# A two-layer graph network: sixteen groups of scatters moved beside the last node stage

## The edit

The edges are handed over in reversed order, so that destinations fall. The steps of `edge_phase_1` are written out without loops; six node groups are taken a step in place of four and five, so that the node branch ends at step 34; and GpSimd reads its indices from the kept arrays directly. The scatters of groups 0 to 32 stay in the steps, those of 33 to 35 follow after the last gather, and those of the other 13 groups (26 pairs) are issued in `final_phase` from sums held in SBUF (`hold`). A small table `need` is worked out: for each block of 1,024 nodes, the last pair of scatters that has a destination at or above the block's first node, plus one; the load of the block waits until so many pairs have landed. In `final_phase` GpSimd no longer adds: ACT makes count times shift, DVE makes the product and both sums, and ACT issues the stores. The diff, cut (the removed lines of `edge_phase_1` are in the listing above):

```diff
+LIVE, DRAIN = 33, 3
+HELD = EG - LIVE - 2
+SCATTER_ORDER = tuple(range(LIVE + DRAIN)) + (EG - 2, EG - 1) + tuple(range(LIVE + DRAIN, EG - 2))
+PAIRS = 2 * EG
+NB = NG // 2
+BLOCK = 2 * W
+assert sorted(SCATTER_ORDER) == list(range(EG))
+def tot_of(k, g):
+    if g < LIVE or g >= EG - 2:
+        return k.tot[:, g % 2, :, :]
+    i = g - LIVE
+    return k.hold[:, i * G * C1:(i + 1) * G * C1].rearrange("p (t c) -> p t c", c=C1)
+def scatter_pair(pool, k, aggrows, at):
+    g, pair = SCATTER_ORDER[at // 2], at % 2
+    if at:
+        for u in range(2):
+            pool.wait_ge(k.scattered[u], 16 * at)
+        settle_waits(pool, k.pool_mark)
+    for u in range(2):
+        j = 2 * pair + u
+        pool.indirect_dma_start(out=aggrows, out_offset=bass.IndirectOffsetOnAxis(ap=k.scatter_row[:, g * G + j:g * G + j + 1], axis=0),
+                                in_=tot_of(k, g)[:, j, :], in_offset=None, compute_op=ALU.add).then_inc(k.scattered[u], 16)
...
+        dst_kept = k.hold[:, 0:ET]
+        pair_max = k.hold[:, 6 * W:6 * W + PAIRS]
+        begin = k.hold[0:PAIRS, 7 * W:7 * W + NB]
...
+        V = 6
+        U_END = -(-(NG + 1) // V)
+        BN_AT = U_END
+        Y_AT = BN_AT + 1
+        STEPS = EG + 4
+        assert Y_AT * V + NG <= (LIVE + 3) * V
...
+                def gather(g, j):
+                    s = g % 4
+                    if j == 0 and g >= 4:
+                        pool.wait_ge(s_made, done(g - 4))
+                        pool.wait_ge(d_made, done(g - 4))
                         settle_waits(pool, k.pool_mark)
+                    for to, got, row in ((hs, hs_in, k.src_row), (hd, hd_in, k.dst_row)):
                         pool.indirect_dma_start(out=to[:, s, j, :], out_offset=None, in_=hrows,
+                                                in_offset=bass.IndirectOffsetOnAxis(ap=row[:, g * G + j:g * G + j + 1], axis=0)).then_inc(got[s], 16)
+                for t in range(EG):
                     for half in range(2):
+                        for j in (2 * half, 2 * half + 1):
+                            gather(t, j)
+                        if 0 <= t - 4 < LIVE:
+                            if half == 0:
+                                pool.wait_ge(tot_out, done(t - 4))
+                            scatter_pair(pool, k, aggrows, 2 * (t - 4) + half)
+                for g in range(LIVE, LIVE + DRAIN):
+                    for pair in range(2):
+                        scatter_pair(pool, k, aggrows, 2 * g + pair)
...
+                V_.scalar_tensor_tensor(dst_kept, k.dst_f[:, :], float(NODES), k.dst_f[:, :], ALU.is_lt, ALU.mult).then_inc(need_dve, 1)
+                dve.wait_ge(need_dve, 1)
+                n = 0
+                for first, end in ((0, LIVE + DRAIN), (EG - 2, EG), (LIVE + DRAIN, EG - 2)):
+                    some = dst_kept[:, first * G:end * G].rearrange("p (k u) -> p k u", u=2)
+                    last = V_.tensor_tensor(pair_max[:, n:n + 2 * (end - first)], some[:, :, 0], some[:, :, 1], ALU.max)
+                    n += 2 * (end - first)
+                last.then_inc(need_dve, 1)
+                dve.wait_ge(tables_made, 2)
+                V_.tensor_copy(turn[:, :], turn_i[:, :])
+                V_.tensor_copy(begin, begin_i[:, :])
+                dve.wait_ge(need_pe, 1)
+                V_.reduce_max(top[:, :], ps_n[0][0:PAIRS, 0:P], AX.X).then_inc(need_dve, 1)
+                dve.wait_ge(need_dve, 3)
+                V_.tensor_scalar(begin, begin, top[:, :], turn[:, :], ALU.is_le, ALU.mult).then_inc(need_dve, 1)
+                dve.wait_ge(need_pe, 2)
+                V_.reduce_max(last_turn[:, :], ps_d[0:NB, 0:PAIRS], AX.X).then_inc(need_dve, 1)
+                dve.wait_ge(need_pe, 3)
+                V_.tensor_scalar(k.need[:, :], ps_ef[0:1, 0:NB], 1.0, None, ALU.add).then_inc(need_dve, 1)
...
+                        if 2 <= g < LIVE:
+                            for u in range(2):
+                                act.wait_ge(k.scattered[u], 16 * 2 * (g - 1))
+                        if g >= EG - 2:
+                            for u in range(2):
+                                act.wait_ge(k.scattered[u], 16 * 2 * LIVE)
+                        if g == LIVE:
+                            act.wait_ge(sum_made, done(NG - 1))
+                        A.copy(tot_of(k, g), ps_tot[:, :, :]).then_inc(tot_out, 1)
...
+                def node(t, v):
+                    u = u_at(t, v, 1)
                     if u is not None:
                         pe.wait_ge(hT_out, done(u))
+                        if u >= 1:
+                            pe.wait_ge(uT_made, done(u - 1))
+                        T.matmul(ps_u, k.w_node[:, :], h1T[:, u % 2, :], start=True, stop=True).then_inc(u_made, 1)
+                    u = u_at(t, v)
+                    if u is not None:
+                        pe.wait_ge(h1_in[u % 4], landed(u // 4))
+                        if u >= 1:
+                            pe.wait_ge(hT_out, done(u - 1))
+                        for j in range(G):
+                            last = T.transpose(ps_hT[:, j * P:(j + 1) * P], node_in[:, u % 4, j * C:(j + 1) * C], k.ident[:, :])
+                        last.then_inc(hT_made, 1)
+                    y = y_at(t, v)
                     if y is not None:
+                        pe.wait_ge(uT_in[y % 4], landed(y // 4))
+                        if y >= 2:
+                            pe.wait_ge(y_made, done(y - 2))
                         for j in range(G):
+                            last = T.matmul(ps_n[y % 2][:, j * C:(j + 1) * C], node_in[0:C1, y % 4, j * P:(j + 1) * P], w_out[:, :],
                                             start=True, stop=True)
                         last.then_inc(sum_made, 1)
...
 def final_phase(nc, d, k):
     with Phase(nc, "f") as ph:
-        agg = ph.sb("agg", [P, 8, G, C1])
-        y = ph.sb("y", [P, 8, G, C])
+        D = 4
+        agg = ph.sb("agg", [P, D, 2 * G, C1])
+        term = ph.sb("shift_term", [P, 2, G, C])
         st = ph.sb("stats", [C, 2])
         tmp = ph.sb("tmp", [C, C])
...
             def _(sp):
-                def step(t):
-                    if t.live(6) and t.slot(6, 8) % 2:
-                        g, s = t.group(6), t.slot(6, 8)
-                        sp.wait_ge(y_made, done(g))
-                        sp.dma_start(d["out"][:, tiles(g - 1, 2 * G), :], y[:, s - 1:s + 1, :, :].rearrange("p a t c -> p (a t) c")).then_inc(y_out[s // 2], 16)
-                    if t.live(0) and t.slot(0, 8) % 2 == 0:
-                        g, s = t.group(0), t.slot(0, 8)
-                        sp.wait_ge(sum_made, ago(g + 1, 8))
-                        sp.dma_start(agg[:, s:s + 2, :, :].rearrange("p a t c -> p (a t) c"), d["agg1"][:, tiles(g, 2 * G), :]).then_inc(agg_in[s // 2], 16)
-                steps(sp, step)
-                for s in range(4):
-                    sp.wait_ge(y_out[s], landed(-(-(NG // 2 - s) // 4)))
+                for q in range(NB):
+                    if q >= D:
+                        sp.wait_ge(y_made, 2 * (q - D) + 2)
+                    turns = sp.value_load(k.need[0:1, q:q + 1], min_val=1, max_val=PAIRS + 1)
+                    sp.wait_ge(k.pairs_done, turns)
+                    sp.dma_start(agg[:, q % D, :, :], d["agg1"][:, tiles(2 * q, 2 * G), :]).then_inc(agg_in[q % D], 16)
+                sp.wait_ge(stored, 16 * NB)
...
-                ph.prime(pool)
-                for out in y_out:
-                    pool.sem_inc(out, 16)
-                def step(t):
-                    if t.live(4):
-                        g, s = t.group(4), t.slot(4, 8)
-                        pool.wait_ge(shifts_made, done(g))
-                        pool.wait_ge(scaled, done(g))
-                        pool.tensor_tensor(y[:, s, :, :], y[:, s, :, :], agg[:, s, :, 0:C], ALU.add).then_inc(sum_made, 1)
-                steps(pool, step)
+                before = 2 * (LIVE + DRAIN)
+                for at in range(before, PAIRS):
+                    scatter_pair(pool, k, aggrows, at)
+                    pool.sem_inc(k.pairs_done, 1 + at if at == before else 1)
+                for u in range(2):
+                    pool.wait_ge(k.scattered[u], 16 * PAIRS)
+                pool.sem_inc(k.pairs_done, 1)
...
-                def step(t):
-                    if t.live(5):
-                        g, s = t.group(5), t.slot(5, 8)
-                        dve.wait_ge(sum_made, done(g))
-                        V.tensor_tensor(y[:, s, :, :], y[:, s, :, :], k.R[:, tiles(g), :], ALU.add).then_inc(y_made, 1)
-                    if t.live(3):
-                        g, s = t.group(3), t.slot(3, 8)
-                        dve.wait_ge(agg_in[s // 2], landed(t.turn(3, 8)))
-                        V.tensor_tensor(agg[:, s, :, 0:C], agg[:, s, :, 0:C], a_rows, ALU.mult).then_inc(scaled, 1)
-                steps(dve, step)
+                for g in range(NG + 2):
+                    if g < NG:
```

(133 more changed lines are left out.)

309 lines of the change are left out of this document (144 added, 165 removed).

## The computation

```python
dst = jnp.minimum((50000 * jax.random.uniform(key, (25000,)) ** 2.0).astype(jnp.int32), 49999)
o = jnp.argsort(dst, stable=True); src, dst = src[o], dst[o]
...
def mlp(h, W, b, gamma, beta):
    h = relu(h @ W + b)
    mu, var = mean(h, axis=0), variance(h, axis=0)
    return gamma * (h - mu) * rsqrt(var + 1e-5) + beta
# layer 1
h = maximum(layernorm(x), 0)
node_feat = mlp(h, W_node, b_node, g_node, beta_node)
edge_feat = mlp(edge_attr_4, W_edge, b_edge, g_edge, beta_edge)
message = mlp(concatenate([h[src], h[dst], edge_feat], 1), W_msg, b_msg, g_msg, beta_msg)
x = x + segment_sum(message, dst) + node_feat
```

## Baseline

| what | value |
|---|---|
| median time | 2083.47 us |
| profiled execution, its time | 2089.31 us |
| its span | 2086.8 us |
| share busy: PE, DVE, ACT, POOL | 69%, 51%, 33%, 76% |
| scatters of layer 1 (L911) | 196, mean 1607 ns |
| gathers of layer 1 (L899) | 2 x 196, mean 985 and 965 ns |
| POOL busy in 1200 to 1250 us, and in 1600 to 1650 us | 39.63 us, 39.79 us |
| PE busy in the same two stretches | 41.53 us, 44.58 us |
| granted TensorE clock in them | 0.80, 0.79 |
| DVE, ACT, POOL busy in 1950 to 2000 us | 50.00, 33.86, 33.35 us |
| DMA share and rate in 1950 to 2000 us | 0.73, 237 GB/s |
| first load of the final stage is issued | at 1915.26 us |

### Profiler output for the unedited kernel

The page is one execution under the profiler, slowest core; times in us unless marked ns, Lnnn a source line. Parts: engine busy times, 40 slices in busy tenths (PEclk is TensorE's granted clock), DMA queues, the critical chain, the costliest instruction groups (busy, mean ns, idle before and its releaser), DMA issues. The chain is left out here.

```text
span 2086.8 us, 32965 instructions
## 1 busy us (share of the span) xinstructions
PE 1436.2 (69%) x7262; PEld 1103.9 (53%) x7262; DVE 1060.9 (51%) x4111; ACT 678.4 (33%) x1671; POOL 1577.2 (76%) x1387
## 2 busy tenths in 40 slices
PE   2876666677666179999598888878698889961000
PEld 1655555555555146665366655556687778851000
DVE  3455555454554179999444443343222222212999
ACT  1222222222222059999433222222111111112665
POOL 4488888888886579998577877777777777764666
PEclk9999999999755589999688988887767786765555
DMA  8744444444443257676366656654455554423776
GB/s 316 228 96 94 95 85 93 93 93 94 95 95 65 17 178 229 226 227 214 121 169 141 149 131 138 138 139 87 99 106 105 105 105 98 91 34 70 236 237 213
DMA packets 195305, 278.89 MB, mean 134 GB/s; under 512 B 81798, under 2 KB 119686, under 8 KB 195246
## 3 DMA queue, kind: packets, MB, share of 16 engines
q1 hardware_dynamic: 119982, 229.88, 35.1%
q0 software_dynamic: 75264, 48.33, 19.2%
HBM read 162.03 MB, written 116.05 MB: 133 GB/s over the span
## 5 line engine op out<-in xcount | busy, mean ns | idle before, releaser
L337 POOL DMA_INDIRECT agg<-e_tot,e_scatter_idx x196 | 313.8, 1601 | 110.8 <-issue 58.8
L911 POOL DMA_INDIRECT agg<-e_tot,e_scatter_idx x196 | 315.0, 1607 | 81.9 <-issue 56.4
L323 POOL DMA_INDIRECT e_xs<-in_x,e_gather_idx x196 | 223.5, 1140 | 74.9 <-issue 58.9
L505 PE MATMUL e_ps_pre<-layer_w_e,e_eaT 97*128 97x96 f32 x392 | 129.3, 434 | 207.0 <-ACT e_h L470 180.2
L899 POOL DMA_INDIRECT e_h_src<-h,e_gather_idx x196 | 193.0, 985 | 60.5 <-issue 56.0
L899 POOL DMA_INDIRECT e_h_dst<-h,e_gather_idx x196 | 189.2, 965 | 59.7 <-issue 53.0
L505 PEld LDWEIGHTS e_ps_pre<-layer_w_e,e_eaT 97*128 97x128 f32 x392 | 104.9, 328 | 220.9 <-ACT e_h L470 167.0
L522 PEld LDWEIGHTS e_ps_tot<-e_msg,e_same_dst 128*128 128x128 f32 x784 | 171.0, 330 | 75.6 <-issue 71.7
L522 PE MATMUL e_ps_tot<-e_msg,e_same_dst 128*128 128x96 f32 x784 | 182.5, 427 | 3.7 <-DVE e_same_dst L411 3.7
L420 DVE COPY e_scatter_idx<-all_scatter_row 128x4 int32 (+1 forms) x49 | 8.3, 170 | 295.3 <-DMA agg<-e_tot,e_scatter_idx 295.3
L1238 POOL TENSOR_TENSOR f_y<-f_y,f_agg 128x384 f32<-128x384 f32 x98 | 108.9, 1111 | 62.7 <-DVE f_agg L1282 44.8
(11 more groups left out here) (148 smaller groups left out, 3593.0 us busy)
## 6 DMA issues: line engine op xcount, KB each, us to landing
e_dst_row<-in_dst_row SPq DMA_DIRECT2D x98, 256.0 KB, 3.4
agg<-n_zero SPq DMA_DIRECT2D x49, 388.0 KB, 3.1
f_agg<-agg SPq DMA_DIRECT2D x49, 388.0 KB, 3.4
agg<-e_zero SPq DMA_DIRECT2D x36, 524.0 KB, 9.0
all_x<-in_x SPq DMA_DIRECT2D x49, 384.0 KB, 3.4
n_agg<-agg SPq DMA_DIRECT2D x98, 192.0 KB, 2.6
h<-n_h SPq DMA_DIRECT2D x98, 192.0 KB, 1.9
e_node_in<-h SPq DMA_DIRECT2D x98, 192.0 KB, 4.3
```

The lines of the kernel that those rows point to most:

```text
L323: pool.indirect_dma_start(out=xs[:, s, j, :], out_offset=None, in_=xrows, in_offset=bass.IndirectOffsetOnAxis(ap=gidx[:, s, j:j + 1], axis ...
L337: pool.indirect_dma_start(out=aggrows, out_offset=bass.IndirectOffsetOnAxis(ap=sidx[:, t.slot(6), j:j + 1], axis=0), in_=tot[:, t.slot(6), ...
L505: T.matmul(ps_pre[s][:, j, :], eaT[:, s, j * P:(j + 1) * P], k.w_e0[:, :], start=True, stop=False)
L911: pool.indirect_dma_start(out=aggrows, out_offset=bass.IndirectOffsetOnAxis(ap=sidx[:, t.slot(4), j:j + 1], axis=0), in_=tot[:, t.slot(4), ...
```

## Forecast, written ahead of the run

GpSimd, making descriptors without a pause, was taken to bound layer 1's edge stage. 2083 + 55 (lone scatters) + 53 (TensorE's steps) - 15 (final stage) - 5 (index-copy waits) = 2171 us, range 2120 to 2220.

## On the chip

New time over old: 1.1025, so slower.

The changed kernel takes 2295.31 us (median of 4 runs, 2281.83 to 2305.02) against 2081.59 us before (2077.54 to 2083.55): a ratio of 1.1025, with a 95% interval of 1.0952 to 1.1098. That is 214 us slower. The profiled execution has a span of 2302.1 us, against 2086.8 before.

The account below looks back on a forecast made before the run.

Parts of the forecast that it names:

- the scatters that run alone: Layer 1's scatters: 24 more pairs run alone (32 instead of 8), 55 us more on GpSimd's path.
- no overlap with the final stage: Final stage of layer 1: no load starts before the last scatter has landed; only the small setup, 4 us, is hidden.
- a shorter final stage: Final stage: three VectorE operations of 0.55 us come to the same 1.64 a group; setup and fewer handovers give -15 us.
- the terms for TensorE: Layer 1's edge stage: +35 us in 17 steps with six node groups, some 8 in sum steps, 10 in gather-only steps.
- the sixth sum: Sum steps: 1.3 us more of TensorE in each, adding some 8 us in all.
- The statistics steps: Edge stage: two more node groups make TensorE's step 18.7 us, 20 with waits; over 17 steps +35 us.
- the gather-only steps: Edge-stage steps with gathers only: TensorE, not the 10.2 us of gathers, may set the pace; +10 us.
- 24 x 2.3: Lone scatters: 24 more pairs at 2.3 us extra each, from 6.2 us alone against 3.8 in a step; 55 us.
- 588 descriptors: GpSimd's work in layer 1's edge stage: the change removes none of the 588.
- the way to the other side: Final stage: if loads need not wait, most of 160 us of scatters run under it, about 2030 us; faster 0.07.
- waits on index copies: Waits on index copies that go away with the change: a saving of about 5 us.

## Afterwards

### Why the prediction was wrong in size

The forecast was 2171 us, slower by 88; measured were 2295 us, slower by 214. The direction and three terms held (the scatters that run alone, no overlap with the final stage, a shorter final stage), and the terms for TensorE were far too small.

**Main cause.** With six node groups a step the edge stage of layer 1 follows TensorE and no longer GpSimd, and in the sum steps TensorE runs at the 1.2 GHz level nearly throughout: busy in 336.49 of 350 us at a granted clock of 0.51, where the kernel before had 299.38 us at 0.72. Its work makes the step 24.7 us, against GpSimd's 17.8. In the trace this costs 102.5 us in sum steps 20 to 35, and 84 us in the first 18 steps (41.7 at the start, 42.2 after it); 188.4 us in all up to step 37. With five groups in the sum steps alone, and four of the scatter pairs back in the steps with it, the kernel took 2233.57 us in place of 2295.31. With four and five groups put back, and 20 of the 32 lone scatter pairs back in the steps, it took 2129.45. With three more matmuls added to each sum step the step grew by 5.2 us, as it should if TensorE bounds it.

**The failed step: TensorE's step was priced at an average clock.** The prediction read TensorE's busy time, 14.8 us of a step of 17.8, from a stretch with a mean clock of 0.80. For the sixth sum it added 1.3 us a step, which stays under GpSimd's 17.8 also from the 15.9 us that a sum stretch at 0.79 shows, and gave 8 us in all, without a working; it measured +102.5 us. The larger part is not the sixth group. With five groups a sum step TensorE needed 21.3 us of each step of 21.8 at a clock of 0.53, where the kernel before needed 15.7 us for the same work at 0.75; the sixth group brought it to 23.7. The kernel before could hold 17.8 us because its clock came back within each step (0.50 from 1601 to 1607 us, 1.00 from 1608 to 1617, 0.50 again from 1618 to 1624); after the change it stayed at 0.50 from 1601 to 1671 us. The forecast took it for granted that the clock would stay as it was. The Trainium skill states on its page "TensorE: Matmul & The Clock Gate", section "Part 1: The HAM clock gate", that the low clock is the default and that activity releases it. By that rule a TensorE with so little idle time should be at 2.4 GHz; here it was busy 96% of the time at 0.51, so the trace disagrees, and the measurement decides.

**The statistics steps** were given +35 us and cost 84. About half of that (41.7 us) was not in the sum at all: at the start TensorE works off six node groups a step, busy in 86.95 of 103 us at a mean clock of 0.57, while GpSimd waits for it, 12.91 and 32.61 us. With four groups a step but the steps still without loops, this start was 11.4 us longer than before, so some 30 of the 41.7 us go with the pace; what makes the other 11.4 is open. The rest, 42.2 us over 13 steps, is a step of 21.2 us where 20 were forecast over 17 steps. Here it is not the clock (0.86, against 0.88 before) but the two more node groups and their inputs: TensorE was busy 18.3 us a step, where the forecast had 18.7, and waited 33.1 us in these steps for the loads of node inputs.

**Lone scatters** (32 pairs, 26 of them in the final stage, in place of 8) were given +55 us, with +10 for the gather-only steps; the stretch from step 37 to the last scatter grew by 54.7 us. A lone pair took 5.87 us where 6.2 were taken, and the gather-only steps 10.8 us. (The forecast's 24 x 2.3 should have been 24 x 2.4 = 58 us, and its 588 descriptors are 588 indirect DMAs.)

**No overlap** was right: the first load came at 2153.32 us, after the last scatter at 2149.96. The first block, node 0 upwards, needs every pair. But the way to the other side that the prediction named, 2030 us if the loads need not wait, does not exist either. With the held scatters sent to a table that nobody reads and the loads let through, the kernel took 2280.7 us, and from its last gather to its end 338.9 us in place of 340.3: while VectorE was busy in 90.00 of 90 us, one scatter's descriptors took 98.45 us instead of 1.56, and three scatters came out in 134 us. So letting the loads through by itself is worth 1.4 us in the traces; the rest of the 15 us between 2280.7 and 2295.31 lies ahead of that point, and is less than the changed kernel's own runs differ by (2281.83 to 2305.02).

**The final stage** was given -15 us and gave -22.7 (171.5 to 148.8 us): VectorE's product fell from 1279 to 550 ns without GpSimd's additions beside it, and its operations start 0.47 us apart (107 in 50 us), where the forecast took 0.55. The 5 us more for waits on index copies were not there to be saved: GpSimd had waited 0.3 us for them in the kernel before, and steps 18 to 20, which GpSimd sets in both, took 36.3 us against 36.5.

**What stays open.** Why the clock comes back in the kernel before and not after the change is only partly settled. At five groups TensorE's order within a step decides, as far as one trace of each can say: with the changed order the clock was 0.53, with the old one 0.71. Three more 512-column matmuls a step left it at 0.51. With six groups the old order gave 0.59 and waits for the node inputs (49.7 us of 250), and 2386.66 us. No run had six groups at the clock of before; an estimate from the 15.7 us of five groups and 1.3 for the sixth is 17.0 us, still under GpSimd's 17.8, by which the low clock and not the sixth group as such made TensorE the bound. And 27 us between the kernel with pace and order put back (2114.21) and the kernel before (2086.98) are placed but not explained: 15.6 us at the start and 25.8 behind step 35 (four more lone pairs and steps of up to 21.1 us), less 18 behind the last scatter.

### What to carry to other kernels

Before work is packed denser beside a bound engine, price the other engine at its slowest granted clock, not at the mean of the stretch: if its step at 1.2 GHz (here 21.3 us, at a granted clock of 0.53) is longer than the bound's (17.8), the bound may move. Do not count on hiding scatters whose descriptors GpSimd makes under a stage that keeps VectorE busy without pause on operands in SBUF: here it saved 1.4 us. Beside TensorE's work they took 1.60 us each; whether gaps in VectorE's work would do was not tried. When a stage is to start early, see that the first block it takes is one whose inputs are complete first.

### What the runs showed of the hardware

- TensorE was busy in 336.49 of 350 us with fp32 matmuls, most of them of 96 to 128 columns, each with its own weight load, at a granted clock of 0.51. At five groups a step the same instructions ran at 0.53 or at 0.71 with another order (one trace each).
- GpSimd's descriptors for an indirect scatter took 1.56 us with VectorE idle and 1.60 us with it busy for a fifth of the time (72.64 of 350 us). Beside a VectorE busy without a pause three scatters took 98.45, 1.56 and 27.54 us. Gathers' descriptors took 0.94 us beside DMA engines at their limit (share 1.01).
- A VectorE product on 128x384 fp32 took 550 ns with GpSimd idle and a mean of 1279 ns beside GpSimd's additions.
